# Down sums placed ahead of unpacking on the vector engine, and three single tiles between the first products

### What does this kernel compute?

```python
h = jnp.einsum('bct,bcd->bdt', x, L0_cond_weights[itok])
Wg, Wu, Wd = dequant_nvfp4(gate...), dequant_nvfp4(up...), dequant_nvfp4(down...)
gate = jnp.einsum('th,nh->tn', xt, Wg)
up = jnp.einsum('th,nh->tn', xt, Wu)
inter = gelu_tanh(gate) * up
return x + jnp.einsum('tn,hn->th', inter, Wd)
```

### What was edited?

It reorders instruction lists; no computation is added or taken away. On TensorE the tiles 5, 6 and 7 of the second half (was: 6 and 7) stand between the first products, and the two small products that spread the largest value to all partitions (`spread`) move: the first into tile 2, the second behind a further product. On VectorE one scaling of the gate weights moves behind the search for the largest value, and during unit 1 `add_down(0, 5)` moves ahead of the transpose of the second half of the up weights and of the unpacking of the down weights, `add_down(0, 6)` ahead of `difference_of(1, T1)`. On ScalarE the first high part of the down weights moves ahead of the copies of the last tiles, and two rescalings move back.

```diff
-FIRST_ORDER = ((GATE, C11), "tile 0", (GATE, C21), "tile 1", (UP, C11), "turn", (UP, C21), "spread", (GATE, C12),
-               (GATE, C22), (UP, C12), (UP, C22))
+FIRST_ORDER = ((GATE, C11), "tile 5", (GATE, C21), "tile 6", (UP, C11), "tile 7", (UP, C21), "turn", (GATE, C12),
+               "spread", (GATE, C22), (UP, C12), (UP, C22))
...
             gelu(0, C11)
+            down_hi(0, 0)
             keep_half(1, 3, 0)
             keep_half(1, 3, 1)
-            rescale(0, B11)
-            down_hi(0, 0)
             down_hi(0, 1)
             gelu(0, C21)
             inter_hi(0, C11)
-            rescale(0, B21)
+            rescale(0, B11)
             inter_hi(0, C21)
             act.wait_ge(h_factor_done, 2)
             hidden_hi(1, B11)
             hidden_hi(1, B21)
+            rescale(0, B21)
...
             largest_h(0, 2)
-            scale(0, GATE, 1)
             largest_h(0, 3)
             most_h(0)
+            scale(0, GATE, 1)
             turn(0, GATE, 1)
...
             add_down(0, 4)
             inter_lo(1, C21)
+            add_down(0, 5)
             turn(1, UP, 1)
             shift(1, DOWN, 0)
             shift(1, DOWN, 1)
             mask(1, DOWN)
             scale_units(1, DOWN)
-            add_down(0, 5)
+            add_down(0, 6)
             difference_of(1, T1)
-            add_down(0, 6)
             inter(1, C12)
             turn(1, DOWN, 0)
...
                 for kc in range(KC):
+                    if j == 1 and n == 1 and i == 0 and kc == 3:
+                        spread(h_largest[:, 0:1], 1, h_largest_done, 1, h_top_done)
...
             second_tile(1, 0)
-            spread(h_largest[:, 0:1], 1, h_largest_done, 1, h_top_done)
             second_tile(1, 1)
             second_tile(2, 0)
-            second_tile(2, 1)
...
-                    second_tile(3, int(what[-1]))
+                    second_tile(int(what[-1]) // 2, int(what[-1]) % 2)
```

### What does the profiler show before the change?

The page is one execution under the profiler, slowest core; times in us unless marked ns, Lnnn a source line. Parts: engine busy times, 40 slices in busy tenths (PEclk is TensorE's granted clock), DMA queues, the critical chain, the costliest instruction groups (busy, mean ns, idle before and its releaser), DMA issues.

```text
span 967.4 us, 12594 instructions
## 1 busy us (share of the span) xinstructions
PE 955.2 (99%) x4516; PEld 445.6 (46%) x4516; DVE 738.0 (76%) x948; ACT 379.8 (39%) x546; POOL 420.3 (43%) x369
## 2 busy tenths in 40 slices
PE   7998999999999999999999999999999999999998
PEld 7743444444444444444444444444444444444443
DVE  4978787777868778686877768687776868778546
ACT  2583453343434333333443333443333343433321
POOL 5568583442616344261534527144351724536000
PEclk9999999999999999999999999999999999999999
DMA  8401101110100111011011101101110010100013
GB/s 223 77 12 21 15 13 17 19 12 12 24 12 13 13 23 13 12 19 16 13 12 22 15 13 16 21 13 12 18 19 12 13 24 13 12 1 0 1 44 131
DMA packets 143360, 23.92 MB, mean 25 GB/s; under 512 B 138626, under 2 KB 138626, under 8 KB 143298
## 3 DMA queue, kind: packets, MB, share of 16 engines
q1 hardware_dynamic: 142290, 22.60, 13.4%
q0 software_dynamic: 384, 0.39, 0.2%
q10 hardware_dynamic: 624, 0.12, 0.1%
HBM read 18.89 MB, written 4.19 MB: 24 GB/s over the span
## 4 chain that ended last, share of the span: by engine, by line
PE 94%; ACT 2%; DVE 2%; issue 1%; DMA 0%; SPq 0%; DVEq 0%
PE bank L1078 30%; PE bank L1080 30%; PE bank L1079 30%; PE bank L1062 3%; DVE shifted L733 0%; ACT hidden L520 0%; ACT split L584 0%; DVE acc L873 0%; ACT hidden L525 0%; DMA split<-L_cond_weights 0%; ACT hidden L513 0%; DVE h_full L837 0%; DVE h_full L833 0%; ACT w_down L556 0%; DMA who_first<-itok_B 0%
## 5 line engine op out<-in xcount | busy, mean ns | idle before, releaser
L1078 PE MATMUL bank<-hidden,w_hi 128*128 128x512 f16 x888 | 337.6, 380 | 0.0
L1079 PE MATMUL bank<-hidden,w_hi 128*128 128x512 f16 x888 | 337.6, 380 | 0.0
L1080 PE MATMUL bank<-hidden,w_lo 128*128 128x512 f16 x888 | 337.6, 380 | 0.0
L873 DVE SCALAR_TENSOR_TENSOR acc<-bank,down_unit,acc 128x512 f32<-128x512 f32 x256 | 189.6, 741 | 83.7 <-PE bank L1080 82.4
L1078 PE MATMUL bank<-w_down,split 128*128 128x512 f16 x512 | 194.5, 380 | 2.8 <-DVE acc L873 2.8
L1080 PE MATMUL bank<-w_down,split 128*128 128x512 f16 x512 | 194.6, 380 | 0.0
L1079 PE MATMUL bank<-w_down,split 128*128 128x512 f16 x512 | 194.5, 380 | 0.0
L575 ACT ACTIVATE part<-part,gate_unit 128x512 f32<-128x512 f32 x90 | 64.8, 720 | 243.8 <-DVE part L850 243.8
L1078 PEld LDWEIGHTS bank<-hidden,w_hi 128*128 128x128 f16 x888 | 86.9, 98 | 111.1 <-ACT part L563 9.4
L850 DVE TENSOR_TENSOR part<-bank,part 128x1024 f32<-128x1024 f32 x90 | 109.2, 1213 | 34.9 <-PE bank L1080 33.4
L1080 PEld LDWEIGHTS bank<-hidden,w_lo 128*128 128x128 f16 x888 | 87.0, 98 | 105.3 <-issue 0.8
(11 more groups left out here) (95 smaller groups left out, 815.6 us busy)
## 6 DMA issues: line engine op xcount, KB each, us to landing
acc<-x SPq DMA_DIRECT2D x8, 512.0 KB, 5.7
packed<-L_ffn_gate_W_packed SPq DMA_DIRECT2D x64, 64.0 KB
packed<-L_ffn_up_W_packed SPq DMA_DIRECT2D x64, 64.0 KB, 2.0
packed<-L_ffn_down_W_packed SPq DMA_DIRECT2D x64, 64.0 KB, 2.3
out<-acc SPq DMA_DIRECT2D x16, 256.0 KB, 2.0
scales<-L_ffn_gate_scales SPq DMA_DIRECT2D x64, 4.0 KB
scales<-L_ffn_up_scales SPq DMA_DIRECT2D x64, 4.0 KB, 2.0
scales<-L_ffn_down_scales SPq DMA_DIRECT2D x64, 4.0 KB, 2.2
```

The lines of the kernel that those rows point to most:

```text
L873: nc.vector.scalar_tensor_tensor(tile, down_bank(k), down_unit[:, u % 2:u % 2 + 1], tile, ALU.mult, ALU.add).then_inc(acc_done, 1)
L1078: nc.tensor.matmul(ps, a_hi, b_hi, start=(opens and n == 0), stop=False, skip_group_check=True)
L1079: nc.tensor.matmul(ps, a_hi, b_lo, start=False, stop=False, skip_group_check=True)
L1080: made = nc.tensor.matmul(ps, a_lo, b_hi_for_lo, start=False, stop=(n == len(terms) - 1), skip_group_check=True)
```

### How fast was the old version?

| | before |
|---|---|
| median of 3 runs | 970.69 us (969.88 to 970.74) |
| profiled execution, its own time | 969.21 us |
| span of its trace | 967.4 us |
| TensorE (PE) busy | 955.2 us, 99% |
| VectorE (DVE) busy | 738.0 us, 76% |
| GpSimd (POOL) busy | 420.3 us, 43% |
| ScalarE (ACT) busy | 379.8 us, 39% |
| mean granted TensorE clock | 0.998 |

### What happened to the run time?

About level: a run takes 0.39% more time than it did.

The changed kernel took 974.1 us (median of 7 runs, 972.51 to 974.59), the kernel before 969.88 us in the same session. The ratio is 1.0039, with a 95% interval of 1.0029 to 1.0049: 4.2 us slower by the medians, 3.8 us by the ratio.

A forecast was written before the change was run, and what follows sets the result against it. TensorE was taken as the bound, busy 955.2 of 967.4 us. The moved sums' +1.2 us and the late tile's +1.0 us gave about +2.1 us: 972.8 us, range 968.0 to 975.5; faster 0.20, within 0.2% 0.37, slower 0.43.

The forecast's parts named there:

- The wait of 2.84 us on the sixth down sum goes: TensorE, 90.53 to 93.37 us: the sum should end near 89.4 us; wait plus slower products behind it worth about 4.7 us.
- The next deadline takes that gain: Unit 2's second gate and up products need VectorE's `inter(1, C22)`: waiting until 103.4 us, over 3 us, leaving 0.7 us gain.
- The lower clock follows that wait again: TensorE behind the new wait in unit 2: products at the lower clock cost 1.9 us, making +1.2 us net.
- The tile moved between the first products removes no TensorE work: TensorE's first products: the engine only does the same work in another order, so no TensorE work is saved.
- The last tile comes one product, 2.6 us, later, and the chain behind it 1 to 2 us late: Last tile, ScalarE's chain to the first down sum: a short new wait there, 1 us or so left at unit 2.
- The way to the other side: Not slower if ScalarE's reorder absorbs the late tile and unit 2's wait keeps the clock: 970.0 us; 966.0 with all 4.7 kept.

### Why was the prediction right, and what it mis-sized?

The change makes the kernel 4.2 us slower (974.1 against 969.88 us; 3.8 us by the ratio of 1.0039). The forecast was 2.1 us slower (972.8 over a first median of 970.69 us). **The main cause is the new order of the tiles on TensorE.** With the tiles, and the two small products behind the last of them, put back and all else changed, the kernel took 970.16 us, ratio 1.0004; with all but the moved sums it took 973.29 us, ratio 1.0033. The moved sums, alone, took 971.02 us, ratio 1.0009. Against the moved sums alone the changed kernel has its last tile 4.03 us later, and with it, 3.03 us later, the product at which TensorE waits longest.

*The wait of 2.84 us on the sixth down sum goes.* Right: with the moved sums the eighth down product, which needs that sum, starts without a wait. The slower instructions behind the wait were put at 1.9 us; twelve took 4.29 us where twelve at the upper level take 2.60, so they cost 1.7.

*The next deadline takes that gain.* Right. The second up product of unit 2 was forecast to wait over 3 us (4.0 by the forecast's own times, 99.4 to 103.4 us); it waited 3.07 us in the changed kernel and 3.06 us with the moved sums alone. The second gate product, which had been named beside it, has no wait. What the up product waits for ends a chain through a transpose, GpSimd's sums, low parts and scaling, and another transpose. That chain is one sum (0.67 us) later, since the moved sum stands ahead of its first transpose. Of the gain 0.7 us was to be left: with the moved sums alone the product starts 1.18 us later than before (105.31 for 104.13), but the last tile starts 1.94 us later already (46.61 for 44.67: gathered matrices that came late, and more first instructions at the lower clock); less that, the product is 0.76 us sooner. The net of the moved sums was forecast as +1.2 us; alone they measured +0.9 us (-0.1 to 1.7 by the interval). With 3.2 us of VectorE's work ahead of that chain left out (most of two differences, so the values are not the reference's), the changed kernel took 971.21 us and the way from the last tile to the product became 1.97 us shorter, so the backlog really holds the product.

*The lower clock follows that wait again.* Right in most runs, as far as the mean granted clock tells. In the traces (one run of each kernel) of the changed kernel and of the moved sums alone it did not follow; in the one with the old tile order and the one with the last tile sooner, with the same wait, it did. But the first two traces have a mean granted clock of 1.000, while six of the seven runs of the changed kernel and eight of the ten of the moved sums alone have 0.998 or less, as the traces with a fall have (0.996 to 0.998). So the fall is a cost with a chance, of some 0.8 here, and these two traces are the exceptions. What it costs the whole kernel is open: the two runs of the moved sums alone at 1.000 took 970.79 and 971.03 us, no less than the others (969.67 to 972.12).

*The tile moved between the first products removes no TensorE work.* Right, but the step stopped there. Ahead of the first product it had filled time in which VectorE makes the low parts of the first operands, and that product waits for both parts at once. With tile 5 behind it TensorE waits 1.16 us for them (they end at 35.87 us), and the first product starts at 36.01 us where it starts at 36.67 with the tile in its old place: 0.66 us sooner and not the 2.06 us of a tile.

*The last tile comes one product, 2.6 us, later, and the chain behind it 1 to 2 us late.* This is the term that was mis-sized. Between the kernel with the moved sums alone and the changed one the last tile is 4.03 us later: 2.6 us for the product, 2.06 us for the tile that now stands ahead of it too, less the 0.66 us of the earlier start. 1.0 us of it is regained on the way, so the first down sum is 3.00 us later, the third down product waits 1.27 us for it, and the second up product of unit 2 starts 3.03 us later (108.34 for 105.31 us). Of this "1 us or so" had been put into the sum; it was 3.0, and with the +0.9 us of the moved sums that makes 3.9 of the measured 3.8 to 4.2 us. A shorter backlog does not bring it back: with the 3.2 us of VectorE's work left out of both kernels the new tile order still cost 3.16 us (971.21 and 968.05), and TensorE itself reached that product 2.56 us later (103.16 and 100.60 us, its start less its wait).

*The way to the other side.* It was to end not slower if ScalarE's new order absorbed the late tile and the wait in unit 2 was too short for the clock to fall. Of 4.03 us 3.00 were left at the first sum. Whether ScalarE's order regained the other 1.0 us is not shown, as no kernel here has the new tiles with its old order; in the two traces with the old tiles the way from the last tile to the first sum is not shorter with ScalarE's new order (25.95 us) than with its old one (25.32).

### What carries over to other kernels?

Removing a wait on the critical engine is worth only what lies between it and the next deadline of the same helpers; find the next product's operand and its end in the trace before booking the gain. Work that a saturated engine does ahead of a product may be what hides that product's operands: look up when they are ready before moving it behind. And when a tile is moved behind others, add up all that now stands ahead of the last one of its kind, since the reduction over all tiles waits for that one. Last, compare the mean granted clock of the traced execution with those of the other runs before taking its stretch behind a wait for the usual one.

### What did the runs show of the hardware?

The clock after nearly equal waits did not go one way. After 2.84 us in the kernel before and 2.82 us in the changed kernel with the two sums put back the instructions behind started 0.43 us apart, the spacing of the lower level (1.2 GHz); after 3.06 to 3.07 us four traces split, two at 0.43 us and two at 0.22 us (2.4 GHz). Behind three of the four falls twelve instructions took 3.96 to 4.29 us where twelve at the upper level take 2.60, and behind the fourth fifteen took 6.19 us: 1.4 to 2.9 us more. The Trainium skill, on the page "TensorE: Matmul & The Clock Gate", section "What's actually happening", says that there are just these two levels and that the point of the change varies from run to run of the same kernel. The spacings of 0.22 and 0.43 us agree with the first. For the second there is one trace of each kernel only, but the mean granted clock differs between runs of one kernel, as in the moved sums alone: 1.000 in two, 0.998 in seven and 0.996 in one.

In all eight traces the first f16 instructions start 0.43 us apart, the spacing of the lower level, although TensorE had been busy with the 64x64 f32 products of the tiles almost without a gap from 6.1 to 35 us. The spacing fell to 0.22 us behind five to twelve of these 128x512 instructions: nine in the kernel before, twelve in the changed one. The granted clock that the profile gives for this stretch (35 to 45 us) is 1.00 all the same, so here only the spacing shows the level, and what the tiles themselves ran at is not shown.

The gathered matrices came about 1 us late for TensorE in seven traces and on time in one, that of the kernel before; two traces of a pair can differ by that much with no change in the code behind it.
